# The stretch after the experts of a fused attention, expert and thought block: last token from its raw column, own scores on 32 rows, new order of every engine

## Chip, cores and metric

One Trainium2 chip, all 8 NeuronCores, one launch. Every core works on one half (128 tokens) of one of four sequences; nothing is exchanged between cores. The metric is the device time of the slowest core in microseconds.

## What is computed

The reference is a chain of four residual layers on x (4 x 256 x 256); only the last token matters beside the own rows, for the fourth layer.

```python
x = x + xattn0(ctx, layernorm(x))            # sparse adjacency, sigmoid, top k
x = x + ffn0(layernorm(x))                   # 16 experts, 4 of them weighted per token
x = x + xattn1(layernorm(x), ctx)            # 16 heads of 16, causal, keys and values of ctx
x = x + ffn1(layernorm(x))
# ffn1(x): x_norm = layernorm(x) * in_gamma + in_beta
#   thought = x_norm[:, -1] @ agg_w + agg_b
#   4 times: t = gelu((layernorm(thought) * pn_gamma + pn_beta) @ d1_w + d1_b)
#            thought = thought + t @ d2_w + d2_b
#   out = x + sigmoid(x @ gate_w + gate_b) * (thought @ bc_w + bc_b);  layernorm(out)
```

Every core needs the third layer for the last token before its `thought` can start, and for its own 128 tokens for the gates and the output.

## The kernel before

`chip_program` writes each engine's program by hand; every wait is a semaphore, nothing is reordered. Features lie on the 128 partitions in two halves (`KT` = 2), tokens in the free dimension: column 0 is the last token, columns 1 to 128 the own ones (`TC` = 129). Matmuls that must be exact to fp32 use an fp16 part and its fp16 residue (`three()`: high x high, low x high, high x low), with weights scaled by `WS` = 64.

The first 37 us do the first layer. Then `for e in range(NE + LAG)` runs the 16 experts: TensorE does `gate_up(e)` (L441, fp32; L438 for the split ones) and `down(e - 2)` (L459); ScalarE `ups` (L776), `tanhs` (L782), and the high part of a chunk of the later weights (L810); DVE `ups` (L1072), `gates` (L1066), `products` (h, L1087), `sigmoids` (t, L1077), and the low part of the chunk (L1092); GpSimd scales u (L951). Between them from e = 5 on, two loops prepare the keys of the own scores: head hd gets a copy of the keys that is zero outside of its 16 rows, the high part on DVE (`keys_in_rows`, L1099, 16 instructions) and the low part on GpSimd (L959, 16 instructions). So the own scores multiply full 128 rows.

After the last `down` two chains run on all engines. The last token's: layer norm, `last_query`, `last_scores` (16 heads x 256 keys in one bank), `last_exps`, a transpose (`last_turn`), `last_values`, `last_column`, `last_project`, `aggregate`, `thought`, then four rounds of `first` (d1, with the norm's mean and variance taken on the side: L690, `variance`, GpSimd's `power`) and `gelu`, `gelu_low`, `second` (d2; L670 and L677 are the small matmuls of both), and `broadcast`. The own tokens': `own_q`, eight pairs of heads with `scores` (L544 and the mask, L545), `maxima` (L1251, L1252), `exps` (L844), transposes (`turn`: L562 on TensorE, L853 on ScalarE, L1256 on DVE), `values` (L572), `attended` (L1263, L1264), `own_turn`, `own_x3` (L618 on TensorE), a token norm, `own_norm_turn`, `gates`.

In which order the steps of both chains stand in each engine's queue is written out as text in `orders()`; `name.k` is step k. An engine takes its steps in that order and waits in place. ScalarE changes from the exponential to the gelu table at `gelu_table` (L849), which stands among its steps. Own scores use PSUM banks 0 to 2 in turn, the transposes banks 3, 0, 1, 2.

```python
def turn_bank(j):
    return bank[(j + 3) % 4]
def keys_in_rows(hd):
    dve.wait_ge(k_lo, 1)
    dve.wait_ge(acc_mm, km_experts)
    dve.tensor_scalar(km[:, 0, hd, :], k16[:, 0, hd // HPT, :], const("hmask")[:, hd % HPT:hd % HPT + 1], None,
                      ALU.mult).then_inc(kmhi_ready, 1)
```

## Time and profile before

| what | value |
|---|---|
| timed runs, median of 3 | 143.57 us (143.51 to 145.87) |
| profiled execution, span of the slowest core (core 1) | 141.1 us, 2.47 under the median |
| spans of all cores | 137.3 to 141.1 us |
| busy: TensorE, DVE, ScalarE, GpSimd | 112.2, 104.2, 61.9, 58.1 us |
| mean granted clock of TensorE, core 1 | 0.855 of full |
| loaded | 17.56 MB, of it the constants (`pack`) 607 KB |

The timed runs measure a launch from outside and the span runs from the first to the last instruction of a core, so the two differ by what lies around the span; the profile has no more of it. Shares of the whole span say little here, since the first layer, the experts and the two chains have different limits. The views to read are the timelines of the single engines side by side. In a timeline each row gives the start, the time and, in brackets, how long the engine stood idle before and what ended that; instructions in a queue overlap a little, so the pace of a queue is the distance of two starts.

### The profile page before, as it was taken

Reading aid. Unit: us, or ns where it says so; the run is one execution under the profiler, and the core shown is the slowest. Engines: PE = TensorE matmul, PEld = TensorE weight load, DVE = VectorE, ACT = ScalarE, POOL = GpSimd, SP = SyncE. Lnnn points to the kernel's source line nnn. Section 1 sums busy time; section 2 is a strip of 40 time slices with the busy share of each in tenths; the row PEclk is TensorE's granted clock in tenths of the full one; section 3 lists DMA queues with packets and bytes.
Section 4 is the critical chain, followed back from the end, with each engine's and each line's share of the span. In section 5 each row is a group of like instructions: output and inputs, shape, how many; then the busy total and the mean of one; then the engine's idle time right before and its main releaser. Section 6 shows DMA issues by size and latency. Waiting matters only on the chain.

```text
span 141.1 us, 3049 instructions; the slowest of 8 cores (137.3 to 141.1 us)
## 1 busy us (share of the span) xinstructions
PE 112.2 (80%) x1133; PEld 88.8 (63%) x1133; DVE 104.2 (74%) x339; ACT 61.9 (44%) x147; POOL 58.1 (41%) x84
## 2 busy tenths in 40 slices
PE   1899595565699987999979893998999699786940
PEld 0467424354689987988878793785244499656520
DVE  0189994769626669999999999476368989868552
ACT  3189857631335666444544445112047894210300
POOL 3045587699104353946466565820000110115202
PEclk9999999995555999999999999997589999655555
DMA  2899998962999999832220000000000000000001
GB/s 66 199 310 298 307 348 269 385 186 49 305 358 293 308 338 337 243 87 74 74 77 5 0 0 0 0 5 0 0 0 0 0 5 7 0 5 0 5 0 37
DMA packets 5072, 17.56 MB, mean 124 GB/s; under 512 B 705, under 2 KB 1025, under 8 KB 5058
## 3 DMA queue, kind: packets, MB, share of 16 engines
q1 hardware_dynamic: 5058, 17.37, 39.2%
q8 instruction: 9, 0.15, 0.5%
q14 instruction: 5, 0.04, 0.1%
HBM read 17.24 MB, written 0.13 MB: 123 GB/s over the span
## 4 chain that ended last, share of the span: by engine, by line
DVE 42%; PE 35%; issue 11%; POOL 4%; ACT 4%; DMA 2%; POOLq 1%; DVEq 0%
PE bank L459 6%; DVE scB L1005 5%; DVE h L1087 4%; DVE chain L1092 4%; PE bank L438 4%; DVE top L1001 4%; DVE g L1066 4%; PE bank L544 3%; PE bank L441 3%; DVE xh L1046 2%; DVE u L1072 2%; DVE mx L1251 2%; DMA ctx<-in_ctx 2%; PE bank L670 2%; DVE slots L1099 2%
## 5 line engine op out<-in xcount | busy, mean ns | idle before, releaser
L441 PE MATMUL bank<-xn,slots 128*128 128x129 f32 x192 | 24.4, 281 | 0.0
L441 PEld LDWEIGHTS bank<-xn,slots 128*128 128x128 f32 x192 | 23.0, 196 | 0.0
L951 POOL TENSOR_TENSOR u<-u,scB 128x258 f32<-128x258 f32 x16 | 11.2, 704 | 22.5 <-DVE u L1072 16.2
L459 PE MATMUL bank<-h,slots 128*128 128x129 f32 x96 | 14.2, 292 | 4.6 <-DVE h L1087 4.5
L459 PEld LDWEIGHTS bank<-h,slots 128*128 128x128 f32 x96 | 12.1, 197 | 6.5 <-DVE h L1087 6.3
L782 ACT ACTIVATE t<-g 128x258 f32<-128x258 f32 x16 | 6.7, 419 | 19.2 <-DVE g L1066 19.2
L970 POOL TENSOR_TENSOR crstd<-cvar,mhalf 128x1 f32<-128x1 f32 x5 | 2.7, 548 | 29.8 <-DVE cvar L1188 29.8
L903 POOL TENSOR_TENSOR slots<-stage,slots 128x1536 f16<-128x1536 f32 x4 | 12.4, 3100 | 4.2 <-ACT stage L729 4.2
L959 POOL TENSOR_TENSOR slots<-k,pack 128x256 f16<-128x256 f16 x16 | 12.4, 790 | 0.0
L1087 DVE TENSOR_TENSOR h<-t,u 128x258 f32<-128x258 f32 x16 | 10.3, 641 | 2.3 <-POOL u L951 2.3
L1077 DVE SCALAR_TENSOR_TENSOR t<-t,g 128x258 f32<-128x258 f32 x16 | 10.6, 665 | 0.8 <-ACT t L782 0.7
L776 ACT ACTIVATE u<-bank,ub 128x129 f32<-128x129 f32 x32 | 9.8, 357 | 1.8 <-PE bank L438 1.8
L1066 DVE TENSOR_SCALAR g<-bank,gb 128x129 f32<-128x129 f32 x32 | 9.6, 340 | 0.5 <-PE bank L438 0.5
L1092 DVE SCALAR_TENSOR_TENSOR chain<-stage,chain 128x512 f16<-128x512 f32 x13 | 9.3, 724 | 0.9 <-ACT chain L810 0.9
L844 ACT ACTIVATE slots<-bank,nb 128x256 f32<-128x256 f32 x16 | 6.7, 473 | 6.8 <-DVE nb L1252 6.8
L1001 DVE MAX8 top<-scB 128x8 f32<-128x256 f32 x20 | 7.6, 419 | 2.2 <-ACT scB L716 2.2
L438 PE MATMUL bank<-xh,slots 128*128 128x129 f16 x96 | 8.7, 267 | 0.0
L438 PEld LDWEIGHTS bank<-xh,slots 128*128 128x128 f16 x96 | 8.0, 123 | 0.0
L810 ACT ACTIVATE chain<-stage 128x512 f16<-128x512 f32 x13 | 7.8, 614 | 0.0
L544 PE MATMUL bank<-slots,q 128*128 128x512 f16 x24 | 7.7, 435 | 0.0
L1005 DVE MATCH_REPLACE8 scB<-top,scB 128x256 f32<-128x256 f32 x18 | 7.3, 414 | 0.0
L728 ACT ACTIVATE slots<-stage 128x1536 f16<-128x1536 f32 x4 | 5.9, 1483 | 2.9 <-DMA stage<-in_experts 2.9
(253 smaller groups left out, 237.9 us busy)
## 6 DMA issues: line engine op xcount, KB each, us to landing
slots<-in_experts SPq DMA_DIRECT2D x12, 768.0 KB, 11.6
stage<-in_chain SPq DMA_DIRECT2D x13, 256.0 KB, 3.8
stage<-in_experts SPq DMA_DIRECT2D x4, 768.0 KB, 5.8
pack<-in_pack SPq DMA_DIRECT2D x1, 607.0 KB, 9.9
late<-in_late SPq DMA_DIRECT2D x1, 256.0 KB
xT<-in_xT SPq DMA_DIRECT2D x1, 129.0 KB, 2.3
wkv<-in_wkv SPq DMA_DIRECT2D x1, 128.0 KB, 3.7
out_x<-slots SPq DMA_DIRECT2D x1, 128.0 KB, 1.7
```

Source lines behind the costliest of these rows:

```text
L438: mm = pe.matmul(o, w16(e, wp, which, kt, m), xh[:, xp, kt, :], start=(n == 0), stop=(n == len(parts) - 1))
L441: mm = pe.matmul(o, w32(e, which, kt, m), xn[:, kt, :], start=(kt == 0), stop=(kt == KT - 1))
L459: mm = pe.matmul(o, w32(e, 2, kt, m), h[:, e % RING, kt, :], start=False, stop=(last and m == kt == KT - 1))
L544: pe.matmul(scores_bank(j)[:, :], q16[:, qp, 2 * j // HPT, :], km[:, kp, two, :], start=(n == 0), stop=False)
L903: pool.tensor_tensor(w[:, WE:2 * WE], split_stage(i), w[:, 0:WE], ALU.subtract).then_inc(w_lo, 1)
L951: pool.tensor_tensor(u[:, e % RING], u[:, e % RING], over(scB[:, e, :]), ALU.mult).then_inc(u_scored, 1)
L959: pool.tensor_tensor(km[:, 1, hd, :], k16[:, 1, hd // HPT, :], const("hmask")[:, hd % HPT:hd % HPT + 1].broadcast_to([P, SEQ]), ALU.mult). ...
L1001: dve.max(top[:, i, :], work[:, i, :]).then_inc(top_ready, 1)
L1005: dve.match_replace(work[:, i, :], top[:, i, :], work[:, i, :], FAR).then_inc(top_removed, 1)
L1066: dve.tensor_scalar(g[:, e % RING, m, :], bank[e % 2][:, m * TC:(m + 1) * TC], gb[:, e, m:m + 1], GLIM * scale, ALU.add, ALU.min).then_inc ...
L1087: dve.tensor_tensor(h[:, e % RING], t[:, e % RING], u[:, e % RING], ALU.mult).then_inc(h_done, 1)
L1092: dve.scalar_tensor_tensor(chain16[:, 1, c], stage_chunks[:, i % NSTAGE, :], WS, chain16[:, 0, c], ALU.mult, ALU.subtract).then_inc(chain_ ...
```

## The change

Four things at once, the loops of the first layer and of the experts' own matmuls excepted.

The last token's query comes from the raw column of x2: `last_query` is now like `aggregate`, a product with the mean taken out afterwards (`qsum`, the sums of the columns of wq) and the scale put on behind it. Its scores are made twice: as rows for the maximum (`last_scores`) and with the keys on partitions (`last_keys`), from which `last_shift` takes the maximum by a matmul; the exponentials so come out turned, and the values come as a column of features (`last_values`), from 16-bit parts (`v16`, whose low part GpSimd makes ahead of the experts). The own queries come from the centered x2 without the scale, which goes into the exponentials (`pscale`, made by `own_scale` on GpSimd).

The own scores use 32 rows: two heads share a quarter of the partitions, and `kpar` holds the keys with the odd or the even heads zeroed. This takes 4 instructions of DVE in e = 6 to 9 and none of GpSimd in place of 16 and 16. The masks are written first (`masks`), then the scores of three pairs into three banks, one after another in each of the three parts.

The thought's rounds: `land` writes the high part of the column times gamma first, straight from the sum; the mean is read from PSUM without a copy.

Every engine has a new order; the transposes of the own probabilities alternate between banks 3 and 5, and the 60 matmuls `sums` stand among the steps behind `last_shift`.

```diff
-            "last_exps own_q exps.0 exps.1 exps.2 exps.3 exps.4 exps.5 exps.6 turn.0 exps.7 turn.1 gelu_table turn.2 turn.3 "
+            "own_hi own_turned last_exps own_q exps.0 exps.1 exps.2 exps.3 exps.4 turn.0 exps.5 exps.6 exps.7 gelu_table gelu.0 turn.1 turn.2 turn.3 "
...
+        BATCH = 3
+        batches = [range(i, min(NP, i + BATCH)) for i in range(0, NP, BATCH)]
         def scores_bank(j):
-            return bank[j % 3]
+            return bank[j % BATCH]
         def turn_bank(j):
-            return bank[(j + 3) % 4]
+            return bank[3 + 2 * (j % 2)]
...
+            pe.wait_ge(chain_lo, 1)
+            for m in range(KT):
+                for n, (kt, wp) in enumerate((kt, wp) for wp in range(2) for kt in range(KT)):
+                    mm = pe.matmul(bank[5][:, 300 + m:301 + m], chain("wq", wp, kt, m), ones16[:, 0:1], start=(n == 0), stop=(n == 2 * KT - 1))
+            mm.then_inc(qsum_mm, 1)
             keep_warm(2)
...
-            def scores(j):
+            def masks(b):
+                for j in batches[b]:
+                    if j >= BATCH:
+                        pe.wait_ge(p_exp, 2 * (j - BATCH) + 2)
+                    pe.matmul(scores_bank(j)[:, :], identb[:, :], over(maskb[:, :]), start=True, stop=False)
+            def scores(b):
                 pe.wait_ge(q_ready, 1)
...
-                two = slice(2 * j, 2 * j + 2)
                 for n, (kp, qp) in enumerate(((0, 0), (1, 0), (0, 1))):
-                    pe.matmul(scores_bank(j)[:, :], q16[:, qp, 2 * j // HPT, :], km[:, kp, two, :], start=(n == 0), stop=False)
-                pe.matmul(scores_bank(j)[:, :], identb[:, :], over(maskb[:, :]), start=False, stop=True).then_inc(s_mm, 1)
+                    for j in batches[b]:
+                        rows_ = slice(j % 4 * 32, j % 4 * 32 + 32)
+                        mm = pe.matmul(scores_bank(j)[:, :], q16[rows_, qp, j // 4, :], kpar[rows_, kp, j // 4, :, :], start=False, stop=(n == 2))
+                        if n == 2:
+                            mm.then_inc(s_mm, 1)
             def turn(j):
                 pe.wait_ge(p_exp, 2 * j + 2)
-                if j >= 4:
-                    pe.wait_ge(plo_ready, j - 3)
+                if j >= 2:
+                    pe.wait_ge(plo_ready, j - 1)
...
+            def last_keys():
+                for kt in range(2):
+                    for n, (ft, kp, qp) in enumerate(three()):
+                        pe.matmul(bank[7][:, kt * NH:(kt + 1) * NH], k16[:, kp, ft, kt * P:(kt + 1) * P], qlast16[:, qp, ft, :],
+                                  start=(kt == n == 0), stop=False)
+            def last_shift():
+                pe.wait_ge(last_max, 1)
+                pe.matmul(bank[7][:, 0:2 * NH], one[0:NH, :].broadcast_to([NH, P]), diag[:, :].unsqueeze(1).broadcast_to([NH, 2, NH]), start=False, stop=True).then_inc(last_mm, 1)
...
-                        pool.wait_ge(acc_mm, km_experts)
-                        pool.tensor_tensor(km[:, 1, hd, :], k16[:, 1, hd // HPT, :], const("hmask")[:, hd % HPT:hd % HPT + 1].broadcast_to([P, SEQ]),
-                                           ALU.mult).then_inc(kmlo_ready, 1)
...
-            def keys_in_rows(hd):
+            def keys_in_rows(kp, par):
                 dve.wait_ge(k_lo, 1)
                 dve.wait_ge(acc_mm, km_experts)
-                dve.tensor_scalar(km[:, 0, hd, :], k16[:, 0, hd // HPT, :], const("hmask")[:, hd % HPT:hd % HPT + 1], None,
-                                  ALU.mult).then_inc(kmhi_ready, 1)
+                dve.tensor_scalar(kpar[:, kp, :, par, :], k16[:, kp], const("parity")[:, par:par + 1], None, ALU.mult).then_inc(kpar_ready, 1)
...
+            def land(src, add, gamma):
+                at = (PACK_AT[gamma][0] - PACK_AT["in_gamma"][0])
+                for kt in range(KT):
+                    ins = dve.tensor_scalar(parts[:, 0, kt, 2:3], src[:, kt:kt + 1], scaled[:, at + kt:at + kt + 1], added[:, kt:kt + 1], ALU.mult, ALU.add)
+                ins.then_inc(c_hi, 1)
+                columns_done[0] += 1
+                land_rest(src, 1 / WS, add, gamma)
+                lows(2).then_inc(c_slo, 1)
+                dve.tensor_tensor(parts[:, 1, :, 2], cols[:, :, 2], parts[:, 0, :, 2], ALU.subtract).then_inc(c_lo, 1)
```

The queue of DVE from the last maximum on, before (mx and nb are `maxima`; cmean to y are x3_variance and aggregate; the turn is turn.0):

```order
L1251 TENSOR_REDUCE mx<-bank1 128x2 [waits s_mm]
L1252 TENSOR_SCALAR nb<-mx 128x2 [waits dve_step]
L1186 COPY cmean<-bank6 128x2 [waits c_mean]
L1187 SCALAR_TENSOR_TENSOR nvar<-cmean 128x1 [waits dve_step]
L1188 TENSOR_SCALAR cvar<-nvar 128x1 [waits dve_step]
L1194 TENSOR_REDUCE y<-bank7 128x2 [waits c_mm]
L1195 SCALAR_TENSOR_TENSOR y<-gsum,cmean,y 128x2 [waits dve_step]
L1256 TENSOR_TENSOR slots<-bank3,slots 128x512 [waits phi_ready,dve_step]
```

And after (apart is gelu_low.0, slots<-bank3 is turn.0, y<-bank7 is second.0):

```order
L1344 TENSOR_REDUCE mx<-bank1 128x2 [waits s_mm]
L1346 TENSOR_SCALAR nb<-mx,pscale 128x2 [waits pscale_ready,dve_step]
L1299 TENSOR_TENSOR apart<-g8,apart 128x8 [waits gelu_done]
L1350 TENSOR_TENSOR slots<-bank3,slots 128x512 [waits phi_ready]
L1304 TENSOR_REDUCE y<-bank7 128x2 [waits c_mm]
```

The first turn has moved behind the first gelu's low part; x3_variance, aggregate, thought, variance.0, first.0 and activations.0 have moved ahead of the last three maxima.

The queue of TensorE between second.0 (apart) and first.1 (parts), before (128x17 are `values`, 12 for each pair; 128x128 a `turn`):

```order
L670 MATMUL bank7<-apart,chain16 128x1 x16
L677 MATMUL bank7<-apart,chain16 128x2 x16
L572 MATMUL bank4<-vals,slots 128x17 x36
L562 MATMUL bank2<-pack,slots 128x128 x4
L670 MATMUL bank7<-parts,chain16 128x1 x16
L690 MATMUL bank6<-parts,ones16 128x2 x4
L677 MATMUL bank7<-parts,chain16 128x2 x16
```

And after:

```order
L713 MATMUL bank7<-apart,chain16 128x1 x16
L720 MATMUL bank7<-apart,chain16 128x2 x16
L588 MATMUL bank3<-pack,slots 128x128 x4
L598 MATMUL bank4<-vals,slots 128x17 x24
L588 MATMUL bank5<-pack,slots 128x128 x4
L713 MATMUL bank7<-parts,chain16 128x1 x16
```

Before, values.3 to values.5 and turn.7, the last one, stood there; now turn.2, values.0, values.1 and turn.3 do.

The queue of TensorE from own_turn (bank0) to gates' matmuls, before (128x256 into bank1 is own_x3; the two groups with parts are first.2 and first.3, those with apart second.2):

```order
L580 MATMUL bank0<-pack,slots 128x128 x2
L670 MATMUL bank7<-parts,chain16 128x1 x16
L690 MATMUL bank6<-parts,ones16 128x2 x4
L677 MATMUL bank7<-parts,chain16 128x2 x16
L618 MATMUL bank1<-chain16,slots 128x256 x6
L670 MATMUL bank7<-apart,chain16 128x1 x16
L677 MATMUL bank7<-apart,chain16 128x2 x16
L670 MATMUL bank7<-parts,chain16 128x1 x16
L690 MATMUL bank6<-parts,ones16 128x2 x4
L677 MATMUL bank7<-parts,chain16 128x2 x16
L587 MATMUL bank0<-pack,slots 128x128 x2
```

And after, from second.2 on:

```order
L713 MATMUL bank7<-apart,chain16 128x1 x16
L720 MATMUL bank7<-apart,chain16 128x2 x16
L598 MATMUL bank4<-vals,slots 128x17 x12
L612 MATMUL bank0<-pack,slots 128x128 x2
L651 MATMUL bank1<-chain16,slots 128x256 x6
L713 MATMUL bank7<-parts,chain16 128x1 x16
L733 MATMUL bank6<-parts,ones16 128x2 x4
L720 MATMUL bank7<-parts,chain16 128x2 x16
L619 MATMUL bank0<-pack,slots 128x128 x2
```

own_turn and own_x3 stood around first.2; they now stand behind second.2, values.7 and ahead of first.3.

## Rows read from the trace of the kernel before

**Rows 1.** Windows of core 1: us, busy PE, PEld, DVE, ACT, POOL, clock, DMA, GB/s.

```profile
56.90:88.00 31.10, 26.68 (x224) 25.03 (x221) 30.95 (x74) 14.01 (x38) 18.95 (x27) 1.00 0.21 59
...
90.50:111.40 20.90, 19.56 (x179) 10.93 (x176) 13.65 (x50) 7.31 (x18) 1.55 (x2) 0.84 0.00 1
111.40:122.24 10.84, 9.04 (x228) 8.39 (x228) 9.82 (x44) 6.85 (x15) 1.64 (x3) 0.93 0.01 4
122.24:133.73 11.49, 9.62 (x187) 7.27 (x188) 7.81 (x44) 2.07 (x9) 3.40 (x5) 0.50 0.01 3
133.73:141.10 7.37, 1.95 (x8) 0.75 (x7) 3.08 (x11) 0.00 (x0) 0.74 (x1) 0.50 0.05 18
```

**Rows 2.** Timeline of DVE, expert loop: start us, us, instruction.

```profile
51.47 0.43 DVE L1077 SCALAR_TENSOR_TENSOR t<-t,g 128x258 f32<-128x258 f32 x1
...
63.82 0.28 DVE L1072 TENSOR_SCALAR u<-u 128x258 f32<-128x258 f32 x1
...
65.19 0.83 DVE L1077 SCALAR_TENSOR_TENSOR t<-t,g 128x258 f32<-128x258 f32 x1
65.94 0.63 DVE L1099 TENSOR_SCALAR slots<-k,pack 128x256 f16<-128x256 f16 x1
66.50 0.68 DVE L1092 SCALAR_TENSOR_TENSOR chain<-stage,chain 128x512 f16<-128x512 f32 x1
67.10 0.28 DVE L1072 TENSOR_SCALAR u<-u 128x258 f32<-128x258 f32 x1
...
86.63 0.28 DVE L1072 TENSOR_SCALAR u<-u 128x258 f32<-128x258 f32 x1
```

**Rows 3.** Timeline of GpSimd (POOL) beside the same step.

```profile
64.94 1.55 POOL L959 TENSOR_TENSOR slots<-k,pack 128x256 f16<-128x256 f16 x2
```

**Rows 4.** Timeline of TensorE (PE), expert loop.

```profile
57.19 2.00 PE L441 MATMUL bank<-xn,slots 128*128 128x129 f32 x16
59.03 1.06 PE L459 MATMUL bank<-h,slots 128*128 128x129 f32 x8
59.92 1.95 PE L441 MATMUL bank<-xn,slots 128*128 128x129 f32 x16
```

**Rows 5.** Timeline of DVE: a maximum, its scaling, a turn's low part.

```profile
110.65 0.68 DVE L1251 TENSOR_REDUCE mx<-bank 128x2 f32<-128x512 f32 x1
111.37 0.17 DVE L1252 TENSOR_SCALAR nb<-mx 128x2 f32<-128x2 f32 x1
...
115.96 0.69 DVE L1256 TENSOR_TENSOR slots<-bank,slots 128x512 f16<-128x512 f32 x1
```

**Rows 6.** Timeline of TensorE: one pair of own scores and its mask.

```profile
107.25 0.81 PE L544 MATMUL bank<-slots,q 128*128 128x512 f16 x3
107.89 0.38 PE L545 MATMUL bank<-maskb,identb 128*128 128x512 bf16 x1
```

**Rows 7.** Timeline of ScalarE (ACT): last exponentials and the table load.

```profile
111.98 0.85 ACT L844 ACTIVATE slots<-bank,nb 128x256 f32<-128x256 f32 x2
...
113.34 1.28 ACT L849 ACT_TABLE_LOAD   x1
```

**Rows 8.** Timeline of TensorE: values x3, a turn, own_x3.

```profile
118.32 1.05 PE L572 MATMUL bank<-vals,slots 128*128 128x17 f16 x36
119.23 0.64 PE L562 MATMUL bank<-pack,slots 128*128 128x128 f32 x4
...
125.46 1.44 PE L618 MATMUL bank<-chain,slots 128*128 128x256 f16 x6
```

**Rows 9.** Timeline of DVE: second.0, attended, second.2, second.3.

```profile
118.72 0.15 DVE L1224 TENSOR_REDUCE y<-bank 128x2 f32<-128x6 f32 x1
...
122.24 0.26 DVE L1263 RECIPROCAL rs<-bank 128x16 f32<-128x16 f32 x1
...
128.43 0.15 DVE L1224 TENSOR_REDUCE y<-bank 128x2 f32<-128x6 f32 x1
...
133.73 0.17 DVE L1224 TENSOR_REDUCE y<-bank 128x2 f32<-128x6 f32 x1 [1.19 <-PE bank L677]
```

More of the change, by code:

```diff
@@ L74, in orders @@
         "pe": (
-            "own_spread last_query last_scores own_q last_turn last_values scores.0 scores.1 scores.2 last_column scores.3 "
[3 rows of a table removed]
+            "last_query warm.1.2 own_mean own_turned last_scores last_keys own_q masks.0 last_shift sums last_values scores.0 last_project "
+            "aggregate masks.1 scores.1 turn.0 first.0 masks.2 scores.2 turn.1 second.0 turn.2 values.0 values.1 turn.3 "
+            "first.1 turn.4 values.2 values.3 turn.5 second.1 turn.6 values.4 turn.7 first.2 values.5 values.6 second.2 values.7 own_turn own_x3 "
+            "first.3 own_norm_turn gates second.3 broadcast "),
         "act": (
-            "last_exps own_q exps.0 exps.1 exps.2 exps.3 exps.4 exps.5 exps.6 turn.0 exps.7 turn.1 gelu_table turn.2 turn.3 "
-            "turn.4 turn.5 gelu.0 turn.6 turn.7 gelu.1 own_turn gelu.2 own_norm_turn gelu.3 gates "),
+            "own_hi own_turned last_exps own_q exps.0 exps.1 exps.2 exps.3 exps.4 turn.0 exps.5 exps.6 exps.7 gelu_table gelu.0 turn.1 turn.2 turn.3 "
+            "turn.4 gelu.1 turn.5 turn.6 turn.7 gelu.2 own_turn own_norm_turn gelu.3 gates "),
         "dve": (
-            "last_norm norm_constants last_query own_norm last_max last_turn own_q last_values maxima.0 maxima.1 maxima.2 "
[4 rows of a table removed]
+            "last_variance last_centered own_center last_query own_lo last_max own_stats last_low own_q last_column norm_constants maxima.0 last_x3 "
[3 rows of a table added]
         "pool": (
-            "power.1 power.2 power.3 power.4 own_power.0 x3_beta power.5 "),
+            "power.1 own_power.0 own_scale power.2 power.3 power.4 power.5 power.6 own_power.1 x3_beta "),
     }
@@ L698, in second @@
                 high_weights("d2", 360, HT, KT, D, lambda xp, kt: apart[:, xp, kt])
[L700 to L705 removed]
+            run = {"last_query": lambda: normed("wq", 1, KT, D, 0), "last_scores": last_scores, "last_keys": last_keys, "last_shift": last_shift,
+                   "last_values": last_values, "last_project": lambda: product("wout", column, 2), "aggregate": lambda: normed("agg", 3, KT, D),
+                   "first": lambda k: normed("d1", k + 4, HT, HID), "second": second, "sums": sums, "broadcast": broadcast,
+                   "own_mean": own_mean, "own_turned": own_turned, "own_q": own_q, "masks": masks, "scores": scores, "turn": turn, "values": values,
+                   "own_turn": own_turn, "own_x3": lambda: own_project("wout", bank[1], o16, o_hi, o_lo).then_inc(x3_mm, 1),
+                   "own_norm_turn": own_norm_turn, "gates": gates, "warm": warm_up}
             for name, args in run_order["pe"]:
```

339 lines of the change are left out of this document (188 added, 151 removed), and 10 rows, old and new, of the table text.

## Prediction

> **What bounds the kernel now.** The page's first line gives the span of the slowest of the eight cores, 141.1 us, 2.47 us under the median of the timed runs (143.57 us). Whatever lies outside the span I leave as it is, so every sum below is made on the span and gets 2.47 us at the end.
>
> Then cut the span where the work changes kind [rows 1]. From 56.9 to 88.0 VectorE (DVE) is busy 30.95 of 31.10 us at full TensorE clock and with the DMA engines at 21%: the expert loop is bound there by DVE and by nothing else. I call T the end of the last down projection, 90.5 us here. From T on no engine is full: DVE is busy 13.65 of the 20.9 us up to the last maximum, 9.82 of the next 10.84, 7.81 of 11.49, 3.08 of 7.37. The tail is bound by waits between queues that run in a fixed order, so what counts is which instruction stands in front of which.
>
> **The expert loop (e = 5 to 15).** One step of DVE [rows 2]: u at 63.82, then g and h, t at 65.19, key rows at 65.94, chunk at 66.50, next u at 67.10, 3.28 us. Two of these shrink. The t of 65.19 took 0.83 us while GpSimd worked on its own key rows [rows 3]; the t of 51.47, with GpSimd idle, took 0.43. The sixteen L959 are gone, so t costs 0.40 less in each step from e = 7 on. The sixteen L1099 also go, 0.56 of the step here (65.94 to 66.50). Four instructions of 2x256 elements replace them, in e = 6 to 9; such a shape isn't in the trace, so between 0.3 (half of this one, which ran beside GpSimd) and 0.68 (the chunk of as many elements, in another form), and I take 0.4. DVE's step is then 3.28 - 0.40 - 0.56 = 2.32 us, or 2.7 with a new key instruction.
>
> The Trainium skill ("SBUF — State Buffer") says that GpSimd and a DVE instruction with two SBUF inputs take one pair of ports in turn, and the second waits for the first to finish. By that rule t comes down to 0.43 as well, since nothing of GpSimd's stands beside it any longer except in e = 15; the pair of 0.83 and 0.43 agrees.
>
> What is late next is TensorE: gate and up took 1.84 us (57.19 to 59.03), down 0.89 (to 59.92) [rows 4], so no step is under 2.73. Seven steps took 22.81 us (u of e = 8 at 63.82, of e = 15 at 86.63), 3.26 each. TensorE's gate and up of e = 8 starts at 59.92, that of e = 15 would start 7 x 2.73 later, 79.0, with small bubbles 79.4, and end at 81.25. Behind it: g 0.6, h(14) 0.6, t(15) 0.8 (the rows arithmetic of GpSimd still runs beside it), h(15) 0.4, and the last down, 1.0, with waits of 0.05 each: 3.7 us, to 85.0. I say T = 85.3, 5.2 us earlier; 3 if part of the wait was not DVE's, 6 without bubbles.
>
> **T to the last maximum.** Before: 20.9 us. After, walked queue by queue, with the durations of like instructions and 0.05 to 0.08 us for each handover: TensorE does eight small matmuls (0.22), the raw column and its square are split by T + 1.15, x2 lands at 1.5, the variance at 1.9, its root from GpSimd at 2.55, the spread query at 3.15. Scores of the last token 4.0, its maximum 4.6. On TensorE last_keys, own_q and masks.0 stand in front of last_shift, which so ends at 5.95; the exponentials at 6.3. Then the 60 matmuls of `sums`, moved from before the queries, hold last_values to 7.3; last_column is done at 9.2. The long row of small steps of the last token is thus well ahead: before, its column waited on TensorE behind three pairs of own scores.
>
> But all eight maxima now stand behind it. Each takes 0.68 plus 0.17 [rows 5], about 0.8 at the pace of the queue (the second starts while the first ends), eight 6.6 us, and last_x3 (1.05), x3_variance, aggregate (0.8), thought (1.1), variance.0, first.0, activations.0 (1.3) stand between them: 10.9 us of work from 9.4 on. Scores.1 waits for the exponentials of pair 2 (14.6), scores.2 for those of pair 4 (19.4). That adds some 1.7 us, and the last maximum ends at T + 22.1, against 20.9.
>
> The own scores themselves come in groups of three pairs on 32 rows each. Three scores matmuls took 0.64 and their mask 0.22 [rows 6] (107.25 to 107.89, and a third of that), 0.215 us for each of 512 columns. The trace has no matmul on distinct quarter arrays. Either they run one after another as now (nine in 1.94 us) or three at once (0.65); 1.3 us in scores.1 and 0.6 in scores.2 hang on it. The Trainium skill ("TensorE: Matmul & The Clock Gate", Packing small matmuls) says that they run at once when their row groups differ, and I take 0.65; no run here shows it yet. This gain is not on the path except in those two places, as DVE and ScalarE set the pace.
>
> **From the last maximum to `attended`.** Before: 10.84 us. The order below the diff shows two things. First, DVE waits for gelu_low.0 ahead of turn.0. gelu.0 stands behind exps.7 and the table load: 0.85 + 1.28 [rows 7] and 0.2 for what runs behind it, so at T + 24.5, and DVE stands idle 2.6 us with turn.0 ready; R0, the start of second.0, is at 25.6 (before: 118.72 [rows 9], T + 28.2). Second, TensorE has turn.2, values.0, values.1 and turn.3 ahead of first.1, and values.1 waits for DVE's turn.1, which stands behind the whole of second.0. Walk: second.0's block 25.6 to 26.7 on DVE, turn.1 to 27.4 (a turn is 0.69 [rows 5]), values.1 and turn.3 (twelve of 36 in 0.91, and four transposes, 0.5 [rows 8]) to 28.2, first.1 0.93 (36 small matmuls as well), its mean at 28.9, variance.1 0.6, turn.2 0.7 (30.2), turn.4 on TensorE, DVE's turn.3 at 31.4, values.3 and turn.5 0.8, second.1 0.9: R1 at 33.3. One round is 7.7 us where two took 9.7 (118.72 to 128.43). The third round has less in it: turn.5 to 35.0, turn.7 (TensorE), first.2 to 36.5, variance.2, turn.6, first.2, activations.2, turn.7 and gelu_low.2 on DVE to 39.0, R2 at 39.6. `attended` follows second.2's block (1.2): T + 40.8, against 122.24 - 90.5 = 31.7 [rows 9]. That is 18.7 us instead of 10.84. The least it can be is DVE's own work: eight turns 5.0, three blocks 3.5, variances, sums and activations 3.0, and the idle 2.6: 14.1.
>
> **From `attended` to the last second, and the end.** Before: 11.49. After: attended 0.7, own_turn 0.65 + 0.4, own_x3 1.44 [rows 8], and only now first.3 (0.75 to its mean), variance.3 0.6, x3 and its statistics 1.3, y and activation 0.7, own_norm_out 0.5, its turn 1.1, gelu.3 0.3, second.3 behind the gates (1.5 + 0.95): some 10.6 with handovers. `second.2` to `second.3` so takes 11.8 us where it took 5.3 (128.43 to 133.73 [rows 9]). The end from there, 7.37 us [rows 1], is unchanged.
>
> The cheaper parts: dropping the copy of the mean saves 0.2 per round, early parts of gamma start first 0.3 earlier but TensorE isn't free for it; both are in the walk. The v16 residue on GpSimd (about 1.1) falls into its idle time ahead of the first u. The constants shrink by 131 of 607 KB, loaded before this stretch: nothing, or 0.4 us at the 310 GB/s or so of a busy slice of the page.
>
> **Sum.** 85.3 + 22.1 + 18.7 + 10.6 + 7.4 = 144.1, with 0.2 for a spell at half clock such as the profiled core had before: 144.3 against 141.1. Plus 2.47: 146.8 us, 3.2 slower (2.2%).
>
> **Rivals.**
> Interleaving without loss: the waits that I walk through overlap better than I see, and the middle part falls to its floor of 14.1: 139.7 + 2.47 = 142.2 us. For it: DVE was busy 9.82 of 10.84 there before, in an order with the same number of queues. Against: gelu_low.0 and values.1 wait by the order itself.
> The scores are TensorE's (this ends faster): before, DVE was idle 7.25 of its first 20.9 us. If nine matmuls in 0.65 and the earlier column close 3 of them and the floor holds too, 142.2 - 3 = 139.2 us. The decisive point is the last maximum at T + 19 instead of 22. Against: 10.9 us of DVE work from T + 9.4.
> Quarter arrays that run in turn: scores.1 and .2 cost 1.9 us more, 148.7. The Trainium skill ("TensorEngine Tiling (Array Packing)", Key Properties) adds that a change of tiling mode drains TensorE, which speaks against the many changes here; the time of this rival stands without it.
> The loop was not DVE's alone: T comes 2 us earlier, not 5.2: 150.0. For it: TensorE was busy 26.68 of 31.10 us in that stretch. Against: DVE 30.95.
>
> **Chances.** Forecast 0.45, own range 144.5 to 149.5; no-loss 0.22; scores 0.08; turn by turn 0.14; loop 0.11. A difference of 2% is about what a measurement of this kernel can tell from no change: 140.7 to 146.4. The forecast lies just beyond, so 0.26 of its 0.45 is slower and 0.19 within; the last two rivals are slower (0.25); of no-loss 0.17 is within and 0.05 faster, and the scores rival is faster. Faster 0.13, same 0.36, slower 0.51. The range is 140.5 to 150.0.
>
> **What would show it.** Right: in the loop t at 0.43 and DVE no longer full, steps of 2.7 to 2.9; DVE idle about 2.6 us ahead of gelu_low.0; TensorE idle ahead of values.1; first.3 behind own_x3; `attended` about 41 us behind T. Wrong: steps still over 3.1 us; a last maximum before T + 20; `attended` before T + 37, which would mean that my walk adds waits that overlap.

## The result and the profile after

The changed kernel takes 154.59 us (median; 154.28 to 155.43), the kernel before on the same chip 143.66 us. The ratio is 1.080, 95% interval 1.073 to 1.088. The forecast said slower, but 146.8 us in a range that ended at 150.0. In all tables the times are medians of all runs, while the ratios leave out runs in which the cores of one die ran longer at a lower clock (x2 has one of 158.38 us).

| | forecast | changed kernel, core 2 | before, core 1 |
|---|---|---|---|
| T, end of the last down (mean of 8 cores) | 85.3 | 86.7 (84.8) | 90.5 (90.5) |
| T to the last maximum | 22.1 | 26.5 | 20.9 |
| last maximum to `attended` | 18.7 | 21.6 | 10.8 |
| `attended` to second.3 | 10.6 | 10.8 | 11.5 |
| second.3 to the end | 7.4 | 7.4 | 7.4 |
| span | 144.3 | 153.0 | 141.1 |

The same cut of the span as [rows 1], for core 2 after the change (us, then busy PE, PEld, DVE, ACT, POOL, clock, DMA, GB/s):

```profile
56.90:84.00 27.10, 26.12 (x238) 25.74 (x236) 25.76 (x67) 16.30 (x43) 8.07 (x13) 1.00 0.34 105
86.66:113.20 26.54, 18.15 (x239) 10.04 (x234) 18.03 (x78) 8.66 (x20) 3.47 (x7) 0.67 0.01 1
113.20:134.79 21.59, 13.70 (x288) 12.81 (x288) 11.67 (x55) 7.36 (x18) 1.09 (x2) 0.50 0.01 2
134.79:145.60 10.81, 6.58 (x87) 4.54 (x88) 4.61 (x19) 1.34 (x5) 2.76 (x4) 0.50 0.01 2
145.60:153.00 7.40, 1.96 (x8) 0.76 (x7) 3.08 (x11) 0.00 (x0) 0.76 (x1) 0.50 0.05 18
```

And the clock over the whole span, from the page (tenths of full speed, 3.8 us a slice):

```profile
PE   1898578193899897999999879449536697643850
...
PEclk9999999955557999999999999555555555555555
```

The last column but two is the clock. Before, the three stretches behind T had clocks of 0.84, 0.93 and 0.50; now they have 0.67, 0.50 and 0.50. From T + 9 to 12 us to the end TensorE is at its lower level of 1.2 GHz, on all eight cores (0.757 to 0.793 over the span; before 0.855 to 0.898). Before, seven of eight cores had one dip of 3 to 7 us around T or behind it, and all were then at 2.4 GHz until T + 27 to 30 us. Here the first dip behind T never ends.

The loop did what was forecast, and a little more. DVE after the change (start, us, instruction):

```profile
63.06 0.42 DVE L1125 SCALAR_TENSOR_TENSOR t<-t,g 128x258 f32<-128x258 f32 x1
63.40 0.34 DVE L1147 TENSOR_SCALAR slots<-k,pack 128x512 f16<-128x512 f16 x1
...
72.38 0.29 DVE L1120 TENSOR_SCALAR u<-u 128x258 f32<-128x258 f32 x1
...
74.80 0.29 DVE L1120 TENSOR_SCALAR u<-u 128x258 f32<-128x258 f32 x1
```

and TensorE beside it:

```profile
72.98 1.95 PE L447 MATMUL bank<-xn,slots 128*128 128x129 f32 x16
75.66 1.95 PE L447 MATMUL bank<-xn,slots 128*128 128x129 f32 x16
```

t takes 0.42 in place of 0.83 [rows 3] and the new key instruction 0.34 (forecast 0.4). Single steps of DVE now take 2.42 us in place of 3.28 [rows 2], but others take more, and TensorE's gate and up start every 2.68 us from 62.26 to 81.02: TensorE sets the pace of the loop.

DVE behind it, with its waits in brackets:

```profile
104.93 0.69 DVE L1344 TENSOR_REDUCE mx<-bank 128x2 f32<-128x512 f32 x1 [2.08 <-PE bank L569]
...
111.38 0.69 DVE L1344 TENSOR_REDUCE mx<-bank 128x2 f32<-128x512 f32 x1 [1.66 <-PE bank L569]
...
116.05 0.17 DVE L1299 TENSOR_TENSOR apart<-g,apart 128x8 f16<-128x8 f32 x1 [2.86 <-ACT g L908]
116.13 0.68 DVE L1350 TENSOR_TENSOR slots<-bank,slots 128x512 f16<-128x512 f32 x1
117.03 0.17 DVE L1304 TENSOR_REDUCE y<-bank 128x2 f32<-128x6 f32 x1 [0.21 <-PE bank L720]
...
121.08 0.28 DVE L1200 TENSOR_SCALAR nvar<-bank 128x1 f32<-128x1 f32 x1 [2.05 <-PE bank L733]
...
126.23 0.17 DVE L1304 TENSOR_REDUCE y<-bank 128x2 f32<-128x6 f32 x1 [0.81 <-PE bank L720]
...
134.79 0.25 DVE L1357 RECIPROCAL rs<-bank 128x16 f32<-128x16 f32 x1
```

The waits named in the forecast are there: 2.86 us at gelu_low.0 with turn.0 ready behind it (forecast 2.6), and 2.05 us at variance.1, whose matmuls stand behind values.1 and turn.3. TensorE in the same places:

```profile
103.44 1.46 PE L569 MATMUL bank<-slots,q 32*128 32x512 f16 x9
...
111.28 1.12 PE L588 MATMUL bank<-pack,slots 128*128 128x128 f32 x4
115.97 0.59 PE L713 MATMUL bank<-apart,chain 128*128 128x1 f16 x16 [3.58 <-ACT apart L907]
...
119.09 0.49 PE L598 MATMUL bank<-vals,slots 128*128 128x17 f16 x12 [0.73 <-DVE slots L1350]
119.43 1.09 PE L588 MATMUL bank<-pack,slots 128*128 128x128 f32 x4
120.32 0.61 PE L713 MATMUL bank<-parts,chain 128*128 128x1 f16 x16
```

A turn's four transposes take 1.09 us in place of 0.64 [rows 8]: that is the half clock.

### The profile page after: what moved, and what is told of

Its sections match the earlier page's. It is cut to its first block, busy times and chain, and to the rows that moved or that the text cites. A ratio compares the mean times of both kernels' runs of the same rounds, so it can differ in the third digit from the quotient of the medians.

```text
span 153.0 us, 3071 instructions; the slowest of 8 cores (149.1 to 153.0 us)
## 1 busy us (share of the span) xinstructions
PE 111.2 (73%) x1153; PEld 90.5 (59%) x1153; DVE 100.8 (66%) x342; ACT 63.6 (42%) x148; POOL 47.7 (31%) x71
## 4 chain that ended last, share of the span: by engine, by line
PE 42%; DVE 21%; ACT 12%; DMA 9%; issue 7%; POOL 5%; SPq 1%; POOLq 1%; DVEq 0%
PE bank L447 11%; DMA stage<-in_experts 9%; PE bank L465 6%; PE bank L444 4%; PE bank L588 3%; ACT slots L772 3%; ACT stage L773 3%; ACT slots L893 3%; DVE mx L1344 2%; PE bank L713 2%; DVE xh L1094 2%; POOL slots L952 2%; PE bank L569 2%; DVE slots L1350 2%; PE bank L462 2%
## 5 line engine op out<-in xcount | busy, mean ns | idle before, releaser
L447 PE MATMUL bank<-xn,slots 128*128 128x129 f32 x192 | 25.4, 288 | 0.0
L447 PEld LDWEIGHTS bank<-xn,slots 128*128 128x128 f32 x192 | 24.1, 203 | 0.0
L1001 POOL TENSOR_TENSOR u<-u,scB 128x258 f32<-128x258 f32 x16 | 11.0, 687 | 27.8 <-DVE u L1120 22.1
L1012 POOL TENSOR_TENSOR crstd<-cvar,mhalf 128x1 f32<-128x1 f32 x6 | 3.3, 558 | 44.7 <-DVE cvar L1201 44.7
L465 PE MATMUL bank<-h,slots 128*128 128x129 f32 x96 | 13.3, 282 | 0.5 <-DVE h L1135 0.4
L893 ACT ACTIVATE slots<-bank,nb,pscale 128x256 f32<-128x256 f32 x16 | 8.1, 562 | 11.8 <-DVE nb L1346 11.8
L588 PE MATMUL bank<-pack,slots 128*128 128x128 f32 x32 | 8.8, 430 | 2.2 <-DVE slots L1350 2.2
L902 ACT ACTIVATE slots<-bank 128x512 f16<-128x512 f32 x8 | 4.8, 595 | 9.8 <-PE bank L588 9.8
L588 PEld LDWEIGHTS bank<-pack,slots 128*128 128x128 f32 x32 | 5.7, 216 | 4.0 <-issue 3.1
L1344 DVE TENSOR_REDUCE mx<-bank 128x2 f32<-128x512 f32 x8 | 5.5, 689 | 3.8 <-PE bank L569 3.7
```

What stands on the lines that cost most here:

```text
L447: mm = pe.matmul(o, w32(e, which, kt, m), xn[:, kt, :], start=(kt == 0), stop=(kt == KT - 1))
L465: mm = pe.matmul(o, w32(e, 2, kt, m), h[:, e % RING, kt, :], start=False, stop=(last and m == kt == KT - 1))
L588: mm = pe.transpose(turn_bank(j)[:, c:c + P], pr[:, hd, kt * P:(kt + 1) * P], ident)
L893: act.activation(pr[:, hd, :], scores_bank(j)[:, hd % 2 * SEQ:(hd % 2 + 1) * SEQ], ACT.Exp, scale=pscale[:, 0:1], bias=nb[:, hd:hd + 1]).t ...
L1001: pool.tensor_tensor(u[:, e % RING], u[:, e % RING], over(scB[:, e, :]), ALU.mult).then_inc(u_scored, 1)
```

## Experiments

All times are beside the kernel before on the same chip. "End" is DVE's last instruction, measured from the core's own T, so that the loop's differences between cores drop out. The table gives the median of the eight cores of the profiled execution: the end of the last maximum with its scaling, the start of `attended`, the end of the last instruction.

| run | time us | ratio to before (interval) | mean T | last max. | attended | end |
|---|---|---|---|---|---|---|
| before | 143.66 | | 90.5 | +19.3 | +30.0 | +46.7 |
| changed | 154.59 | 1.080 (1.073 to 1.088) | 84.8 | +26.5 | +48.1 | +64.2 |
| x1 fillers to the gelu | 152.21 | 1.063 (1.057 to 1.069) | 84.6 | +25.2 | +46.5 | +62.5 |
| x2 fillers to the end | 150.34 | 1.046 (1.037 to 1.056) | 85.0 | +24.8 | +44.7 | +59.3 |
| x8 turns early | 147.17 | 1.021 (1.010 to 1.032) | 85.6 | +26.5 | +39.8 | +56.8 |
| x13 both, badly laid | 148.24 | 1.024 (1.010 to 1.038) | 84.8 | +25.5 | +41.4 | +57.5 |
| x14 both | 143.49 | 0.999 (0.995 to 1.004) | 84.0 | +25.2 | +37.0 | +53.3 |
| x4 old order | 144.37 | 1.005 (1.000 to 1.010) | 84.1 | +23.0 | +36.8 | +54.0 |
| x5 old order, fillers | 141.02 | 0.982 (0.974 to 0.990) | 84.1 | +21.4 | +32.9 | +50.5 |
| x10 changed, scores on 128 rows | 158.12 | 1.109 (1.103 to 1.116) | 85.3 | +30.6 | +52.2 | +68.3 |
| x12 before, scores on 32 rows | 151.19 | 1.053 (1.043 to 1.063) | 91.1 | +22.6 | +36.2 | +52.9 |
| x3 x12 with the short loop | 146.24 | none | 83.5 | +22.4 | +36.1 | +52.8 |
| x6 x3 with fillers | 141.56 | 0.984 (0.976 to 0.991) | 83.6 | +21.4 | +34.1 | +51.5 |
| x7 x3 on 128 rows | 137.22 | 0.956 (0.946 to 0.966) | 83.5 | +19.4 | +30.1 | +46.8 |
| x9 masked queries | 136.56 | 0.955 (0.947 to 0.963) | 83.4 | +19.5 | +30.2 | +46.9 |

x3's runs spread from 142.58 to 148.28 us, so no ratio is given for it; x7 and x12 carry what is said of it. The intervals of x5, x6, x8 and x13 reach over a difference of 2%, so these four are read by their places in the trace more than by their times.

**The clock: x1 and x2.** The changed kernel with idle matmuls in TensorE's waits; `keep_warm` multiplies ones into a bank that nobody reads then.

```diff
-            "last_query warm.1.2 own_mean own_turned last_scores ...
+            "last_query warm.1.2 own_mean own_turned warm.1.3 last_scores ...
-            ... last_project aggregate masks.1 ...  turn.1 second.0 turn.2
+            ... last_project warm.4.6 aggregate masks.1 ...  turn.1 warm.4.16 second.0 turn.2
                     if j >= BATCH:
+                        keep_warm({4: 4, 5: 4, 7: 6}.get(j, 0), bank[4])
                         pe.wait_ge(p_exp, 2 * (j - BATCH) + 2)
```

> The changed kernel with idle matmuls of 512 columns, results unread, put into TensorE's waits from the last token's query to second.0 (3 ahead of last_scores, 6 behind last_project, 14 between the masks, 16 ahead of second.0), in banks that nobody reads then. Theory A (the clock): the 8.7 us that my prediction missed on the span are TensorE's granted clock, 0.50 from T + 8.6 us to the end on every core; with TensorE kept busy the clock stays at 1.00 up to about T + 26, the last maximum comes at T + 22 to 23.5 instead of 26.5, attended at T + 41 to 44 instead of 48.1, and the time falls to 147 to 150 us. Theory B (the queues wait more than I walked, whatever the clock): last maximum at T + 26 or later, time 154 to 157 us, fillers costing up to 2.

x2 adds, in the same way, 2 ahead of values.1, 5 ahead of turn.4, 4 ahead of turn.7, 3 and 2 around values.6, 8 and 2 around own_turn, 10 ahead of own_norm_turn.

> As the run before, and more such idle matmuls in TensorE's waits from values.1 to own_norm_turn (36 more). Theory A: clock 1.00 up to the gates, attended at T + 39 to 42, second.3 at T + 49 to 52, time 145 to 148 us. Theory B: 154 to 158 us. If only the clock of the stretch before the gelu counts, the same time as x1 within 1 us.

x2, core 1, cut at T, the last maximum, `attended` and second.3:

```profile
84.23:108.55 24.32, 20.70 (x267) 11.62 (x265) 18.03 (x78) 8.65 (x20) 3.45 (x7) 1.00 0.00 1
108.55:128.48 19.93, 17.54 (x321) 12.24 (x319) 11.67 (x55) 7.35 (x18) 1.09 (x2) 1.00 0.01 3
128.48:137.80 9.32, 8.12 (x103) 4.62 (x101) 4.61 (x20) 1.35 (x5) 2.76 (x4) 0.96 0.00 0
137.80:145.20 7.40, 1.95 (x8) 0.75 (x7) 3.08 (x11) 0.00 (x0) 0.77 (x1) 0.50 0.06 20
```

DVE's and ScalarE's work is as in the changed kernel (18.03 and 11.67 us of DVE in the first two stretches of both), only TensorE's clock differs and the fillers stand in its waits, and from T to the end of the span it is 60.97 us here against 66.3 (86.66 to 153.00) there. So some 5.4 us of the span are the clock's on this core, which had no dip; six others had one or two dips of 3 to 7 us, and between the medians it is 4.9 us at the end and 4.3 in time. x1 gave 2.4 of these 4.3: six of its cores still had such dips, and all fell for good at T + 29 to 33. Both ran short of what theory A expected (x1 by 2.2 us, x2 by 2.3), and theory B, no gain at all, is wrong. Less than half of what the change lost came back.

**The order: x4 and x8.** x4 keeps every new operation and writes the queues in the old order, all maxima ahead of x3_variance, own_turn around first.2, four turn banks.

> The changed kernel with all its new operations, but maxima, turns, values, thought, own_turn and own_x3 in the order of the kernel before in all queues (and its four turn banks). Theory A': the new order leaves TensorE the waits that let the clock fall; with the old one its maxima end at T + 22 to 24, the clock stays 1.00 until the own turns are done, attended at T + 33 to 35, time 139 to 143 us. Rival C: the new operations themselves (masks and scores in threes, last token's raw column) cost the time: 149 us or more.

The clock was at 0.50 from T + 9 to 12 here as well, `attended` came at T + 36.8 and the time is 144.4 us, so theory A' is wrong in the clock and all that hangs on it; but the end comes at T + 54.0 in place of 64.2 at the same clock. Rival C is wrong too. The order (with the turn banks that go with it) is worth 10.2 us. The other 7.3 us by which the end still lies behind that of the kernel before (T + 46.7) come with the low clock and the new operations; x5 below gives 3.5 of them back with fillers alone. x8 leaves the order up to scores.2 and changes what is behind it, in all queues and with four turn banks (for DVE):

```diff
-  gelu_low.0 turn.0 second.0 turn.1 variance.1 turn.2 first.1 activations.1 turn.3 gelu_low.1 turn.4 second.1 turn.5 variance.2 turn.6
-  first.2 activations.2 turn.7 gelu_low.2 second.2 attended own_turn variance.3 own_x3 first.3 activations.3 own_norm_out ...
+  turn.0 turn.1 gelu_low.0 turn.2 second.0 turn.3 turn.4 turn.5 variance.1 first.1 activations.1 turn.6 gelu_low.1 turn.7 second.1 attended
+  variance.2 first.2 activations.2 own_turn gelu_low.2 second.2 own_x3 variance.3 first.3 own_norm_out activations.3 ...
```

> The changed kernel with its order up to scores.2 as it is, and behind it turns ahead of the thought's steps again: DVE turn.0 and turn.1 ahead of gelu_low.0, turn.7 ahead of second.1, attended ahead of variance.2; TensorE first.1 behind values.2 and turn.5 (all turns and values in the first two rounds), own_turn ahead of second.2; four turn banks. No idle matmuls, so the clock should stay at 0.50 from T + 9 on every core and the places compare directly with those of the changed kernel. Theory: the end comes some 16 to 17 us behind attended in every run, so what counts is when attended comes: last maximum unchanged at T + 26.5, attended at T + 39 to 42 instead of 48.1, the end at T + 56 to 58 instead of 64.2: 146 to 149 us. Rival: the interleaving of the maxima is what costs, and this gives under 2 us: 152.5 or more.

x8, core 4, the same four stretches:

```profile
88.13:114.66 26.53, 17.25 (x234) 9.38 (x230) 18.03 (x79) 8.65 (x20) 3.46 (x7) 0.67 0.01 1
114.66:127.91 13.25, 12.68 (x240) 11.66 (x240) 9.05 (x39) 7.01 (x16) 0.55 (x1) 0.50 0.01 3
127.91:139.68 11.77, 8.14 (x139) 6.06 (x140) 7.00 (x38) 1.65 (x7) 3.27 (x5) 0.50 0.01 1
139.68:147.10 7.42, 1.95 (x8) 0.75 (x7) 3.07 (x11) 0.00 (x0) 0.76 (x1) 0.50 0.05 18
```

All as expected. The first stretch is that of the changed kernel to 0.01 us, and at the same clock of 0.50 the second is 13.25 us in place of 21.59. The end lies 17.0 us behind `attended` here, 16.1 in the changed kernel, 16.7 in the one before: once the values of all pairs are done, the way over own_turn, own_x3, norm and gates takes 16 to 17 us at this clock (14.6 in x2, at full clock), whatever the thought does beside it in these runs. So the eight turns must be early, and the new order gave them two to a round of the thought. Of the order's 10.2 us, 7.4 is this. The other 2.8 go with the maxima's mixing with the last token's steps, as x4's last maximum comes 3.5 us earlier than that of x8; no run changes this mixing alone. x8 also shows that TensorE's waits are not all there is to the clock: TensorE is busy 12.68 of the 13.25 us of the second stretch, most of its matmuls there having 1 to 17 columns, and the clock stays at 0.50.

**Both undone: x13 and x14.** x8's order together with fillers, 51 of them where x2 has 75.

> The changed kernel with both causes undone at once: the turns early as in x8 (which alone took the end of DVE from T + 64.2 to T + 56.8) and 45 idle matmuls in TensorE's waits as in x2 (which alone took it to T + 58.8). If the two are separate costs, the end comes at T + 50 to 52 and the time is 140 to 143 us, no longer slower than the kernel before; the last maximum at T + 24.3, attended at T + 35 to 37. If one hides the other (both price the same wait), the end stays at T + 55 or later and the time at 145 to 148 us.

It missed (T + 57.5 at the end, 148.2 us): ahead of turn.1 TensorE waits 2.19 us, the fillers stood behind that wait, and the clock fell 0.1 to 0.7 us behind its end on every core; then 8 fillers took 3.58 us on core 7, where eight take 1.89 in x2. x14 puts 9 ahead of turn.1 and spreads the rest.

> x13 with its idle matmuls laid otherwise. In x13 TensorE stood 2.2 us ahead of turn.1 with its fillers behind that wait; the clock fell there, and 8 fillers took 3.6 us at half speed. Here 9 stand ahead of turn.1, 3 ahead of turn.2, 2 behind values.0, 3 ahead of second.1. If the two causes (late turns, half clock) are separate costs: clock at 1.00 from T + 13 to T + 35 at least on most cores, second.0 at T + 30 (x13: 32.1 to 33.3), attended at T + 36 to 38.5, the end of DVE at T + 52 to 54.5 instead of x8's 56.8 and x2's 58.8, 141 to 144.5 us. If the turns' order already hides what the clock costs: attended at T + 39.5 or later and the end at T + 56 or later, 146 to 148 us.

x14, core 4:

```profile
86.24:111.69 25.45, 23.12 (x266) 11.89 (x262) 18.02 (x79) 8.65 (x20) 3.46 (x7) 0.87 0.00 1
111.69:123.49 11.80, 11.14 (x249) 9.43 (x248) 8.85 (x38) 6.72 (x16) 0.55 (x1) 1.00 0.01 3
123.49:135.06 11.57, 10.55 (x149) 6.78 (x150) 6.99 (x37) 1.65 (x7) 3.27 (x5) 0.70 0.01 1
```

The expected places were met (`attended` +37.0, end +53.3), though four of eight cores still had a dip at T + 19, and the time is that of the kernel before. The late turns (7.4 us) and the clock (4.9 by the median end) give 10.9 together, 1.4 less than their sum: two causes, nearly separate. (x14 holds the clock less long than x2, to T + 36 to 40, so part of the 1.4 may be that.)

**Old order with fillers: x5.**

> The run x4 (new operations, old order) with 43 idle matmuls of 512 columns in TensorE's waits. x4 ran at clock 0.50 from T + 9 us to its end, with the last maximum at T + 23.0, attended at T + 36.8 and DVE's last instruction at T + 54.0. Theory A: the clock stays at 1.00 in most cores, the last maximum at T + 21 to 22, attended at T + 32 to 34, the end at T + 46 to 48.5: 136 to 139 us, faster than the kernel before by 3 to 5%. If the order matters and the clock does not: 143 to 146 us.

+21.4 and +32.9 as expected, but the end only at +50.5: at T + 29 to 36 the clock fell for good in spite of the fillers, and these stand in the queue. 141.02 us, 2 us short of the band.

**The rows: x3, x6, x7, x12.** x3 is the kernel before with one part of the change, the odd and even keys and the scores on 32 rows.

```diff
-                for n, (kp, qp) in enumerate(((0, 0), (1, 0), (0, 1))):
-                    pe.matmul(scores_bank(j)[:, :], q16[:, qp, 2 * j // HPT, :], km[:, kp, two, :], start=(n == 0), stop=False)
+                rows_ = slice(j % 4 * 32, j % 4 * 32 + 32)
+                for n, (kp, qp) in enumerate(((0, 0), (1, 0), (0, 1))):
+                    pe.matmul(scores_bank(j)[:, :], q16[rows_, qp, j // 4, :], kpar[rows_, kp, j // 4, :, :], start=(n == 0), stop=False)
```

> The kernel before with one part of the change alone: keys zeroed for odd and even heads (4 instructions of DVE, none of GpSimd, in place of 16 and 16) and own scores on 32 rows, pair by pair in the old order. My step for the loop says T 5.2 us earlier (the changed kernel shows 5.3 as mean over cores: 84.8 against 90.1) and the tail unchanged at 49 us: 138 to 139.5 us. Rival: the loop's gain is taken back because TensorE then enters the tail at another clock: 141 to 144.

The loop's gain is there (mean T 83.5) but most of it is gone again by the end. x6 tried fillers and x7 took the scores over all 128 rows, with sums of no use.

> The run x3 (kernel before with the keys of odd and even heads and 32-row scores) with 18 idle matmuls in TensorE's waits from own_spread to first.3. x3 was at clock 0.50 for most of the stretch from T + 16 us on most cores. If these waits are what lets the clock fall: end of DVE at T + 46 to 49, 135 to 138.5 us. If it is the 32-row matmuls themselves that don't hold the clock (same busy time of TensorE as before in the scores): the clock falls behind the scores all the same and the time stays at 142 to 147 us.

> The run x3 with the own scores multiplied over all 128 rows of the odd and even keys instead of the head pair's 32 (each score then adds the heads of three other pairs; nothing else is changed, and each matmul has the same 512 columns). Theory R (the rows count): clock at 1.00 from about T + 10 on until the turns are done, as in the kernel before, DVE's end at T + 46 to 48, 136 to 139.5 us. Theory L (the faster loop, not the rows, lets the clock fall): as x3, end at T + 50 to 57, 142 to 147 us.

x6 fell between its two answers: 141.6 us, and the clock still fell in the scores, at T + 15 to 16, on seven of eight cores. x7 gave 137.2 us with the tail of the kernel before to 0.1 us. x3 and x7 have the same instructions but for the rows of the scores. To take the loop out of it as well, x12 is the kernel before with nothing changed but the rows that each own score reads (the keys outside them are zeros):

```diff
-                    pe.matmul(scores_bank(j)[:, :], q16[:, qp, 2 * j // HPT, :], km[:, kp, two, :], start=(n == 0), stop=False)
+                    pe.matmul(scores_bank(j)[:, :], q16[rows_, qp, 2 * j // HPT, :], km[rows_, kp, two, :], start=(n == 0), stop=False)
```

> The kernel before, untouched but for this: each own-scores matmul takes the 32 rows in which its head pair's keys are not zero, instead of all 128 (the products left out are zeros; keys prepared as before, loop as before, each matmul 512 columns as before). Theory R: TensorE's clock falls in or behind the scores, the last maximum comes at T + 21 to 25, the end of DVE at T + 50 to 57 instead of 46.7, 146 to 151 us. Theory L (the shorter loop is what brought the low clock in x3): no change, 143 to 144.5 us.

5.3% slower, every core with its last maximum at T + 22.5 to 22.6. TensorE of x12, core 7, scores of the first pair, and of the fifth and sixth:

```profile
103.25 0.82 PE L544 MATMUL bank<-slots,q 32*128 32x512 f16 x3
104.00 0.39 PE L545 MATMUL bank<-maskb,identb 128*128 128x512 bf16 x1
104.33 0.82 PE L544 MATMUL bank<-slots,q 32*128 32x512 f16 x3
...
108.62 1.35 PE L544 MATMUL bank<-slots,q 32*128 32x512 f16 x3
109.91 0.61 PE L545 MATMUL bank<-maskb,identb 128*128 128x512 bf16 x1
...
110.75 1.46 PE L544 MATMUL bank<-slots,q 32*128 32x512 f16 x3
```

the same of the kernel before, core 7:

```profile
101.24 0.82 PE L544 MATMUL bank<-slots,q 128*128 128x512 f16 x3
101.90 0.38 PE L545 MATMUL bank<-maskb,identb 128*128 128x512 bf16 x1
102.12 0.81 PE L544 MATMUL bank<-slots,q 128*128 128x512 f16 x3
```

and the windows of x12 (T to last maximum, to `attended`):

```profile
93.03:115.60 22.57, 21.11 (x178) 10.58 (x177) 14.03 (x51) 7.41 (x18) 0.94 (x2) 0.80 0.00 1
115.60:129.25 13.65, 12.34 (x230) 11.46 (x228) 9.71 (x45) 6.97 (x14) 1.64 (x3) 0.50 0.01 3
```

TensorE works without a wait that the trace shows; some 5 us into these scores the clock falls all the same and does not come back before the end. In the kernel before, matmuls of the same columns on 128 rows are at full clock from the third pair on at the latest (its core 1 starts in a dip) and stay there until T + 27 to 30. The rows of these matmuls are the only edit, so they bring the low clock in this order, as theory R has it. But the pace is not quite the same: from pair to pair it takes 1.08 us here (103.25 to 104.33) against 0.88 (101.24 to 102.12). Some 0.1 us more pass from the three scores to the mask (0.75 against 0.66) and as much from the mask to the next scores (0.33 against 0.22), at each change between 32 and 128 rows. Whether the clock falls by the idle rows or by these short pauses, no run separates.

**The changed kernel on 128 rows: x10** (each score again sums four pairs).

> The changed kernel with its own scores over all 128 rows (each score adds the heads of three other pairs; they also no longer run three at once, so a group of nine takes 1.94 us at full clock and 3.9 at half). Theory G (in the new order the gaps alone keep the clock down, whatever the rows): clock 0.50 from T + 9 on, last maximum 3 to 5 us later than T + 26.5, 157 to 160 us. Theory R alone (the rows): the clock comes back within some 4 us of its fall as in the kernel before, attended at T + 44 to 46, 150 to 153 us.

158.1 us, and a last maximum 4.1 us later: the time of theory G. Its clock was not quite met, as it came back two or three times for some 3.4 us each and fell for good at T + 32 to 33; nine matmuls one after another cost what three at once had saved. So in the new order the 32 rows are not needed for the low clock. x2 says that fillers in TensorE's waits hold it, but the first fall is not right behind a wait: on core 2 of the changed kernel the clock falls at 95.8, and the last wait before it, 0.92 us, ended at 90.52. What brings that first fall stays open.

**A version that beats both: x9.** The old order, the short loop, and all 128 rows with right sums: not the keys are zeroed outside a pair's rows but the queries, four copies, by ScalarE.

```diff
+                act.wait_ge(q_ready, 1)
+                for g4 in range(4):
+                    act.activation(q4[:, g4] ..., q16 ..., ACT.Copy, scale=const("group")[:, g4:g4 + 1]).then_inc(q4_ready, 1)
...
-                pe.wait_ge(q_ready, 1)
+                pe.wait_ge(q4_ready, min(j, 3) + 1)
...
+                    pe.matmul(scores_bank(j)[:, :], q4[:, j % 4, qp, j // 4, :], kpar[:, kp, j // 4, :, :], start=(n == 0), stop=False)
```

> A version with the right scores and 128 rows in every matmul: the kernel before with the odd and even keys (short loop), and the queries copied four times by ScalarE, each copy zeroed outside 32 rows (4 activations of 128x512, some 0.6 us each, in the 3.2 us that ScalarE stands idle there). Theory R (matmuls on 32 rows don't hold the clock, on 128 they do): clock as in x7, DVE's end at T + 46.7 to 48, 136.5 to 138.5 us, 3.5 to 5% under the kernel before. Rival: ScalarE's copies delay the first exponentials by their whole 2.4 us and the clock falls in that gap: 140 us or more.

ScalarE of x9, core 1: the copies, and the exponentials behind them.

```profile
94.20 0.39 ACT L834 ACTIVATE q<-bank 128x256 f16<-128x256 f32 x1 [0.31 <-PE bank L531]
95.07 2.56 ACT L837 ACTIVATE q<-q,pack 128x512 f16<-128x512 f16 x4 [0.49 <-DVE q L1240]
97.85 2.57 ACT L847 ACTIVATE slots<-bank,nb 128x256 f32<-128x256 f32 x6 [0.22 <-DVE nb L1247]
```

and its windows, the first two stretches behind T of [rows 1]:

```profile
85.61:105.11 19.50, 17.90 (x179) 10.68 (x176) 13.94 (x51) 10.01 (x23) 1.50 (x2) 0.91 0.00 1
105.11:115.81 10.70, 9.03 (x228) 8.37 (x228) 9.69 (x44) 6.72 (x15) 1.64 (x3) 0.95 0.01 3
```

Behind the copies ScalarE still waits 0.22 us for the first maximum, and the end comes at T + 46.9 against 46.8 in x7, which has no copies: they cost next to nothing. 136.56 us, 0.955 of the kernel before.

## Why the prediction was wrong

**The step that failed** is the last one of the sum, "with 0.2 for a spell at half clock such as the profiled core had before". I took the clock of the kernel before as the clock of the new order, and put it neither in the sum nor among the rivals. It was 0.50 from T + 9 us to the end: 5.4 of the 8.7 us by which the span was missed, by x2 (4.9 by the medians). Of the rest, 1.4 us is that T comes at 86.7 on the slowest core against 85.3, and 2.2 us are the walk's; these three exceed 8.7 by the 0.2 that the sum had for the clock, and by rounding. The rows for it stood in front of me: 0.84 in a stretch where TensorE was busy 19.56 of 20.90 us, and my own walk left TensorE waiting ahead of values.1, second.0 and the masks. The Trainium skill ("TensorE: Matmul & The Clock Gate", A second HAM failure mode: psum-queue depth-cycling) describes short waits between groups of matmuls that make the clock swing between its two levels; by that rule the masks' waits for exponentials and turn.1's put the clock among the rivals. The trace of x13 agrees, where the clock fell just behind a wait of 2.19 us on all eight cores; the changed kernel and x8 agree less, as theirs did not swing but stayed at 0.50.

**The walk, without the clock.** In x2, with TensorE at full clock up to second.3, the four stretches are 24.3, 19.9, 9.3 and 7.4 us against my 22.1, 18.7, 10.6 and 7.4: 2.2 us over in sum, with the fillers in it. Two sizes were off that the trace names. The exponentials of a pair took 1.02 us, not 0.85 [rows 7], with the scale from `pscale` in place of a number, as ScalarE in the changed kernel shows:

```profile
105.92 1.02 ACT L893 ACTIVATE slots<-bank,nb,pscale 128x256 f32<-128x256 f32 x2 [3.08 <-DVE nb L1346]
```

The Trainium skill ("ScalarE: Activation LUTs", What ACT_TABLE_LOAD costs) gives some 93 ns more for each pointer operand of an activation; by that figure one more in each of a pair's two activations is an estimated 0.19 us, and the trace agrees with 0.17. And the rounds of the thought were 8.1 and 6.7 us at full clock (second.0 at T + 28.1, second.1 at 36.2, second.2 at 42.9), where I had 7.7 and 6.3.

**Right in kind and size:** the loop (mean T 5.7 us earlier, forecast 5.2) and what bounds it next, TensorE at 2.68 us a step (forecast 2.73) and busy 26.12 of 27.10 us. One sign was off: DVE stayed nearly full as well (25.76 of 27.10). The wait at gelu_low.0 (2.86, forecast 2.6). `attended` last and late: T + 48.1, of which x8 shows 8.3 us to be the turns' place. Behind `attended` 10.8 and 7.4 (forecast 10.6 and 7.4); but first.3 behind own_x3 was named as a cost there and shows none: the end lies 16.1 us behind `attended`, and 16.7 before. The 10.6 was priced from rows at half clock; at full clock x2 has 9.3. Three quarters of the array at once: nine scores matmuls of 512 columns take one row of 0.82 us in x2, 0.75 to the start of the next instruction at 101.53 (forecast 0.65), against 0.81 and 0.64 for three on 128 rows [rows 6]. So they do run three at once, and the 0.1 us over is what x12 shows at a change from 32 to 128 rows; the cost of a change that the forecast names with that rival is there, but small.

```profile
100.78 0.82 PE L569 MATMUL bank<-slots,q 32*128 32x512 f16 x9
```

The rival "quarter arrays in turn" is thus refuted, "no loss" and "scores are TensorE's" as well (in the new order the last maximum came after T + 24 at either clock), and "the loop was not DVE's alone" too. That scores on 32 rows bring the clock down was no rival of mine; x12 puts it at 5.3% in the old order. In the changed kernel x10 shows that they aren't needed for the low clock, so how much of the 5.4 us they would bring there alone stays open. Open is also why x5 lost the clock at T + 29 to 36, where TensorE hardly waited.
